# Moments on GpSimd, unread matmuls behind the tokens, three moved pieces, in a pipelined sequence-mixer kernel

**Profile.** How to read it: one execution, slowest core, us unless ns; L and a number is a source line. 1 busy time by engine, 2 the same in 40 slices (tenths; PEclk the granted TensorE clock), 3 DMA queues, 4 the chain that set the end, 5 groups by cost and what they waited for, 6 DMA issues and landing times.

```text
span 899.7 us, 11601 instructions
## 1 busy us (share of the span) xinstructions
PE 827.5 (92%) x3826; PEld 633.0 (70%) x3826; DVE 601.0 (67%) x1265; ACT 430.8 (48%) x769; POOL 363.7 (40%) x534
## 2 busy tenths in 40 slices
PE   4677778877999999999999999999999999999998
PEld 3565556555777777777777787777777777788886
DVE  6658988987677776767676766766666665344442
ACT  4655667675454545556454535455444444412111
POOL 4777886555244443444343433332222223112210
PEclk8898898997999999999999999999999999999999
DMA  8213221321021122222021211111111111121221
GB/s 282 82 40 126 83 94 59 106 71 47 24 71 47 70 71 71 71 71 71 24 72 71 70 48 47 48 48 47 47 48 47 47 47 48 47 94 47 94 71 47
DMA packets 18705, 61.07 MB, mean 68 GB/s; under 512 B 1939, under 2 KB 3030, under 8 KB 18646
## 3 DMA queue, kind: packets, MB, share of 16 engines
q1 hardware_dynamic: 18596, 60.32, 19.3%
q10 hardware_dynamic: 50, 0.01, 0.0%
HBM read 43.55 MB, written 16.78 MB: 67 GB/s over the span
## 4 chain that ended last, share of the span: by engine, by line
PE 81%; DVE 6%; ACT 6%; POOL 3%; issue 3%; DMA 0%; ACTq 0%; POOLq 0%; DVEq 0%
PE bank L1129 15%; PE bank L1130 15%; PE bank L1131 15%; PE bank L1272 11%; PE bank L1123 6%; PE bank L1176 5%; PE bank L1116 4%; PE bank L1109 3%; PE bank L1256 3%; PE bank L1257 3%; PE bank L1262 3%; ACT normed L586 3%; POOL rstd L446 1%; DVE bn_w L867 1%; DVE z L1046 1%
## 5 line engine op out<-in xcount | busy, mean ns | idle before, releaser
L1129 PE MATMUL bank<-w_hi,x_hi 128*128 128x512 f32 x512 | 210.7, 412 | 0.0
L1130 PE MATMUL bank<-w_lo,x_hi 128*128 128x512 f32 x512 | 202.4, 395 | 0.0
L1131 PE MATMUL bank<-w_hi,x_lo 128*128 128x512 f32 x512 | 202.3, 395 | 0.0
L721 ACT ACTIVATE ff<-bank,par 128x512 f32<-128x512 f32 x128 | 84.5, 686 | 172.6 <-PE bank L1262 172.5
L446 POOL TENSOR_TENSOR rstd<-var,minus_half 128x4 f32<-128x4 f32 x72 | 77.5, 1077 | 206.1 <-DVE var L887 206.0
L894 DVE TENSOR_TENSOR xr<-bank,xr 128x512 f32<-128x512 f32 x128 | 86.4, 690 | 93.1 <-PE bank L1131 93.1
L429 POOL TENSOR_TENSOR rstd_w<-var_w,minus_half 128x1 f32<-128x1 f32 x64 | 48.2, 753 | 227.1 <-DVE var_w L874 225.9
L1272 PE MATMUL bank<-ff,W2T 128*128 128x512 f32 x256 | 128.2, 600 | 5.8 <-ACT ff L721 5.8
L586 ACT ACTIVATE normed<-bank,shift,rstd 128x128 f32<-128x128 f32 x288 | 107.5, 467 | 33.6 <-POOL shift L448 33.5
L882 DVE BATCH_NORM_STATS2 bn<-bank 128x6 f32<-128x256 f32 x144 | 54.6, 421 | 91.1 <-PE bank L1109 90.9
L1131 PEld LDWEIGHTS bank<-w_hi,x_lo 128*128 128x128 f32 x512 | 96.3, 188 | 23.6
(11 more groups left out here) (138 smaller groups left out, 1346.4 us busy)
## 6 DMA issues: line engine op xcount, KB each, us to landing
xr<-in_L_attn_x_dram SPq DMA_DIRECT2D x36, 512.0 KB, 4.1
out_dram<-xr SPq DMA_DIRECT2D x32, 512.0 KB, 2.9
xin<-in_L_attn_x_dram SPq DMA_DIRECT2D x26, 512.0 KB, 3.4
xr<-in_L_ffn_w_ortho_dram SPq DMA_DIRECT2D x8, 512.0 KB, 3.3
xr<-n_L_ffn_base_packed_dram SPq DMA_DIRECT2D x8, 256.0 KB, 3.6
xr<-in_L_attn_W_dram SPq DMA_DIRECT2D x1, 1024.0 KB, 5.1
z<-in_L_attn_Win_dram SPq DMA_DIRECT2D x1, 512.0 KB, 7.2
normed<-in_L_attn_Wout_dram SPq DMA_DIRECT2D x1, 512.0 KB, 6.0
```

The source lines that it names most:

```text
L721: nc.scalar.activation(ff[:, j % 2, :], bank[b][:, :], ACT.Silu, bias=col("b1", layer(c) * FT + j)).then_inc(drained[b], 1)
L1129: mm(ps, hi, w_h, start=first, stop=False)
L1130: mm(ps, hi, w_l, start=False, stop=False)
L1131: return mm(ps, lo, w_h, start=False, stop=last)
```

**Timings so far.**

- median of 3 runs: 901.29 us
- profiled execution, its time / its span: 901.54 us / 899.7 us
- busy share PE, DVE, ACT, POOL: 92%, 67%, 48%, 40%
- PE busy in 125 to 140 us, granted clock: 9.95 of 15.00 us, 0.84
- PE busy in 155 to 170 us, granted clock: 11.02 of 15.00 us, 0.98
- PE busy in 260 to 300 us, granted clock: 40.00 of 40.00 us, 1.00
- chain that ended last, whole span: PE 81%, DVE 6%, ACT 6%, POOL 3%, issue 3%

**Reference program.**

```python
x = x + attn(layernorm(x))            # below
x = x + layernorm(x) @ w.T            # w = dequant(base_packed, scales) + w_ortho, 1024 x 1024

def attn(x):
    h = x @ Win.T + bin               # 1024 -> 128
    for l in range(4):
        y = silu(layernorm(h, ln1))
        h = h + sconv(y) * scl        # complex exponential filter along the sequence
        y = silu(layernorm(h, ln2) @ W1.T + b1)   # 128 -> 512
        h = h + y @ W2.T + b2                     # 512 -> 128
    return layernorm(h, lnl) @ Wout.T + bout      # 128 -> 1024
```

**Patch.** In the first ten stages (`q < BACK`, BACK = 10) variance plus epsilon and negated mean are made by GpSimd inside `root` instead of by VectorE inside `stats`. At the end of slots 1 to 7 TensorE runs 5 or 11 matmuls of 512 columns into bank FF0 that nothing reads. Three pieces are moved: in slot 1 the addition of the first `w_ortho` tile on GpSimd goes behind the MLP's `root`, and on TensorE the transposes of the second front tile go ahead of the MLP's tokens; at the end of slot 8 the first bias addition on GpSimd goes ahead of `carry` and `root`.

```diff
             def root(i, q):
-                pool.wait_ge(var_ready[i], q + 1)
+                pool.wait_ge(var_ready[i], q + 1 if i == 2 else 2 * (q + 1))
+                if i < 2 and q < BACK:
+                    nc.gpsimd.tensor_scalar(var[:, i, :], bn[:, i, :, 2], 1.0 / P, EPS, ALU.mult, ALU.add).then_inc(moment_ready[i], 1)
+                    nc.gpsimd.tensor_scalar(negmean[:, i, :], bn[:, i, :, 1], -1.0, None, ALU.mult).then_inc(moment_ready[i], 1)
+                    pool.wait_ge(moment_ready[i], 2 * (q + 1))
                 nc.gpsimd.tensor_tensor(rstd[:, i, :], var[:, i, :], minus_half[:, :], ALU.pow).then_inc(rstd_ready[i], 1)
...
                 if mid is not None:
                     root_w(1, mid)
-                if w == 0:
-                    add_ortho(w)
+                if n + 1 == MID:
+                    bias(middle_of(n + 1))
                 if m is not None and m + STAGES_PER_CHUNK < STAGES:
                     carry(m)
                 if mlp_of(n + 1) is not None:
                     root(1, mlp_of(n + 1))
+                if w == 0:
+                    add_ortho(w)
...
-                bias(middle_of(n + 1))
+                if n + 1 > MID:
+                    bias(middle_of(n + 1))
...
+                gone = i < 2 and q < BACK
+                if q > 0:
+                    dve.wait_ge(shift_ready[i], q)
                 for r in range(0, R, 2):
                     pair = bank[b][:, r * P:(r + 2) * P].rearrange("p (two d) -> p d two", two=2)
-                    step(vv.bn_stats(bn[:, i, r:r + 2, :].rearrange("p two c -> p (two c)"), pair))
-                settle()
-                if q > 0:
-                    dve.wait_ge(shift_ready[i], q)
-                vv.tensor_scalar(negmean[:, i, :], bn[:, i, :, 1], -1.0, None, ALU.mult)
+                    part = vv.bn_stats(bn[:, i, r:r + 2, :].rearrange("p two c -> p (two c)"), pair)
+                    if gone:
+                        part.then_inc(var_ready[i], 1)
+                    else:
+                        step(part)
+                if gone:
+                    return
+                settle()
+                mean_out = vv.tensor_scalar(negmean[:, i, :], bn[:, i, :, 1], -1.0, None, ALU.mult)
+                if i < 2:
+                    mean_out.then_inc(var_ready[i], 1)
                 vv.tensor_scalar(var[:, i, :], bn[:, i, :, 2], 1.0 / P, EPS, ALU.mult, ALU.add).then_inc(var_ready[i], 1)
...
+                        if j == FT - 1:
+                            for f in fr[1:]:
+                                front_in(f)
                         if j == FT - 1 and w is not None and w > 0:
                             weight_transpose(w)
                         if j == (FT - 1 if filling(n) else 1):
                             if mlp_of(n + 1) is not None:
                                 mlp_tokens(mlp_of(n + 1))
-                    for f in fr[1:]:
-                        front_in(f)
...
                 if filling(n) and filling(n + 1) and win_of(n + 1) is not None:
                     win(win_of(n + 1), 0, KH)
+                if 0 < n < MID - 1:
+                    for i in range(5 if win_of(n + 1) is not None else 11):
+                        mm(bank[FF0][:, :], W1_hi[:, layer(c), 0:P], yn_hi[:, :], start=True, stop=True)
                 prep(n)
```

More of the change, by code:

```diff
@@ L288, in sequence_block @@
         rstd_ready = [sem(f"rstd_ready{i}") for i in range(3)]
+        moment_ready = [sem(f"moment_ready{i}") for i in range(2)]
         shift_ready = [sem(f"shift_ready{i}") for i in range(3)]
```

**Estimate beforehand.** It took one loop from tokens to tokens to bound slots 1 to 9, with TensorE full afterwards. Terms: -5 - 2.2 + 2.4 + 0.5 = -4.3, so 897.0 us, range 892.5 to 902.5.

**Outcome.** Slower: a run takes 0.96% more time than it did.

| | before | changed |
|---|---|---|
| median | 901.39 us (900.79 to 901.55, 4 runs) | 910.75 us (907.59 to 911.03, 4 runs) |
| ratio | | 1.0096, 95% interval 1.0083 to 1.0109 |
| profiled execution, time / span | 901.54 / 899.7 us | 911.03 / 909.2 us |

The change made the kernel slower by 9.4 us, and no part of that lies behind slot 10: from the mixer's last VectorE instruction in slot 10 to the end of the span both profiles take 660.5 to 660.6 us. The page of the changed kernel: span; busy time of PE and POOL; the granted clock in 40 slices; the power instruction on GpSimd.

The account below looks back on a forecast made before the run.

Parts of the forecast that it names:

- What bounds slots 1 to 9: Slots 1 to 9: no engine is full, one loop from tokens to tokens sets the length, savings should reach the end.
- The moments: Roots on GpSimd: hop of 0.36 us saved, two small instructions added per root; later root 0.3 us later in eight slots, +2.4.
- The unread matmuls: TensorE, slots 3, 5 and 7: eleven fill the long wait, clock stays up, 1.9 us each, 5.7 in all, 5 counted.
- The five in the other slots: TensorE, slots with Win work: five unread matmuls fit into the shorter wait of 2.25 us and bring little.
- The bias addition moved ahead: GpSimd: the 2.34 us addition between two roots, moved into idle time of slot 8, gives 2.2 us.
- Slot 1, the weight addition moved behind the root: Slot 1: the scan's end loses its clash with the weight addition, which then delays the front tile; counted +0.5 us.
- The strongest way to the other side: New GpSimd instructions cost 2.04 us like its present pair; later root moves about 3.4 us in eight slots; about 921 us.

**Why the prediction was wrong.**

It forecast 897.0 us, faster, within 892.5 to 902.5; the kernel took 910.75 us (before: 901.39). The main cause is the moments on GpSimd: the kernel before with that part alone took 910.59 us, ratio 1.0096, the whole of the loss, and the changed kernel with that part alone undone took 898.57 us. Of the 13.7 us between the forecast change (-4.3) and the measured one (+9.4), 6.6 are this term (2.4 counted, 9.0 measured over slots 2 to 10), 5 are the gain counted for the unread matmuls, which did not come, and about 1.5 are the moved bias addition; the rest is within the runs' spread.

- **What bounds slots 1 to 9 (one loop from tokens to tokens, whose savings and losses reach the end): right.** From slot 2 to slot 10 the changed kernel lost 9.5 us, and its time is 9.4 us longer.
- **The moments, "+0.3 us in each of eight slots, 2.4 in all": the step that failed, by its size.** The mechanism was named (two more GpSimd instructions in each of two roots in series), and where nothing ran beside them the new instructions cost what was estimated, 0.20 to 0.24 us each. The term was small even by its own numbers: four instructions of 0.2 us less the hop of 0.36 from statistics to power are 0.44 us a slot, 3.5 in eight, not 2.4. The slot paid 1.2 us. With the moments alone, from the first statistics to the power of the first root it is 1.46 us instead of 1.12: the two instructions with the gaps behind them fill 0.60 us (137.41 to 138.01), and of the hop 0.26 us are saved, as GpSimd now starts about 0.10 us behind the first statistics instead of 0.36. The first power then takes 1.52 us instead of 1.23. There VectorE, freed of the moments, unpacks integers beside it from its start; where nothing is unpacked it takes 1.03 us behind the same two instructions, so the traces point to the unpacking, though no run tested it. The second root pays another 0.59 us for its pair (139.90 to 140.49) before its power. Sum: 0.34 + 0.29 + 0.59 = 1.22 us. Nearly all of it counts, because the second root has come onto the path: before, ScalarE went from the first normalised tiles to the second without a wait, and in the changed kernel it waits 0.50 us for the second root. There the mixer's features come 6.95 us behind the statistics instead of 5.77, 1.18 later. With the moments alone slots 2 to 7 and 9 grew by 1.1 to 1.7 us each, 9.3 us together. Slot 8 did not, as its Win matmuls then run at full clock (1.89 us instead of 3.44), which hides the loss.
- **The unread matmuls, "1.9 us in each of slots 3, 5 and 7, I count 5": wrong place, wrong size.** Added alone they leave those three slots as they were, within 0.04 us. The features do take 0.63 and 0.65 us instead of 1.09 each. But ScalarE sets when the second ones can start, so the first gain reaches nothing, and the clock falls just behind the second, over the same W1 matmuls at 0.43 us, the first of which gives back 0.30 us. "The five in the other slots bring little" was wrong too: in slot 8 they keep eight Win matmuls at full clock (1.89 us instead of 3.44), and the slot is 1.8 us shorter. In the changed kernel even that was no gain: with the moments alone the same slot is already at full clock (granted clock 1.00 from 196 to 198 us). In slot 2 of the changed kernel they cost 1.0 us. The changed kernel without them took 909.66 us against 910.75.
- **The bias addition moved ahead, "2.2 us": half right.** Slot 9 wins 2.7 us from it. But the idle time of GpSimd into which it went is VectorE's scan: the two scans take 4.54 us beside it and 2.45 us without, and 2.0 us are paid back in slot 8. This clash was forecast for slot 1 and overlooked in slot 8. Net 0.7 us over slots 8 and 9; the changed kernel with the bias back at its old place took 910.56 us against 910.75, which doesn't resolve it.
- **Slot 1, the weight addition moved behind the root, "+0.5": about right.** It wins 2.1 us in slot 1, as the product on VectorE no longer runs beside it (1.29 us instead of 3.44), and costs 2.2 us in slot 2, where TensorE waits 4.50 us for it. The changed kernel with the addition at its old place took 908.31 us, but that profile was 3.0 us ahead before the addition ran. The other moved piece of slot 1, the front transposes on TensorE, was not tried by itself.
- **The strongest way to the other side (new instructions as dear as GpSimd's present pair of 2.04 us, 921 us): right direction, wrong reason.** They were cheap, at 0.20 to 0.24 us; their number in series, their gaps and the slower power did it. Its reason for thinking so, that VectorE's work beside GpSimd makes GpSimd slow and that behind the statistics there is none, missed the integer unpacking, which the change itself brings nearer to the root. (Its 3.4 us a slot is also below its own terms: two pairs of 2.04 us less the hop are 3.7.)

The clash of the bias addition with the scans is what a rule predicts that is stated in the Trainium skill, SBUF — State Buffer, "SBUF: two separate sides": VectorE and GpSimd share one port pair as an exclusive lock, taken by a VectorE instruction with two SBUF inputs against GpSimd work that reads SBUF. The traces agree: the two scans, whose decay and input both lie in SBUF, take 4.54 us beside the addition against 2.45 without.

What stays open: why with the moments the clock in slot 8 stays up behind an idle time of 2.81 us while in slot 5 it is down behind one of 4.32 us with the same edit; why slot 0's 24 preparation transposes take 4.45 us in some profiles and 2.86 in others; and what decides between the two lengths of slot 10. Whether the start of a kernel differs from kernel to kernel or from run to run is not shown, as each was profiled once.

**What to carry to other kernels.**

A short instruction moved to another engine to save a hop can cost more than the hop if that engine's queue is the path (here 1.2 us a slot for 0.26 saved): count start to start of the next dependent instruction, gaps included, and count it once for every unit that passes the queue in series. Ask also what the engine that was freed will start sooner, and beside what. Here filler matmuls helped only where the work that was slow ended up at full clock; look at which matmuls the remaining half-clock stretch covers, not at how short it is. Before moving GpSimd work into its idle time, read what VectorE runs there.

**What the runs showed of the hardware.**

- GpSimd instructions of 128x4 with immediates take 0.20 us (variance) and 0.23 to 0.24 us (negated mean) with no unpacking beside them, yet start 0.27 to 0.28 and 0.32 us ahead of what follows.
- The same power instruction of 128x4 on GpSimd took 1.03 to 1.04 us in the first roots at the ends of slots 1 and 8, where VectorE unpacks no integers beside it, behind the two new instructions as without them. It took 1.23 us where the unpacking fell on its last half microsecond (kernel before, ends of slots 2 to 7), 1.47 us beside all of it (kernel before, end of slot 1), and 1.52 us with the moments moved (ends of slots 2 to 7). Beside VectorE's subtraction `yn_lo`, which reads two tiles of SBUF, it took 1.38 us (kernel before, 188.40 us). No run takes that work away, so this is read from the traces and not tested.
- Half-clock time in slot 5: 6.8 us before, 3.4 with the unread matmuls alone, 10.2 with the moments alone, 6.8 with both. Halving it by fillers left the slot at 15.08 us against 15.11.
